# A depthwise convolution block and a graph block on one core: feature copies ahead in SyncE's queue, the norms' chain at other columns, two diagonal copies on GpSimd

### Which function is being tuned?

```
y     = affine(conv1x1(x1, fc1))                    # per window: 64 nodes of 24 channels
xn    = y / max(norm(y), 1e-12)
dist  = sq - 2 xn xn^T + sq^T
idx   = top_k(-dist, 9)                             # the node itself and 8 neighbours
feat  = concat(x_i, x_j - x_i)
h     = max over the 9 neighbours of gelu(affine(feat @ ew^T))
out   = affine(conv1x1(h, fc2)) + x1
```

### What does the change do?

SP's loop issues y2 first, then a tile of x1 that lies one iteration further ahead, then the output and the residual. y2 goes in 8 transfers: group 3, which all three node-term products need, is broadcast. `x1_d` gets 128 rows, so that a store and a load of a tile are one transfer each; a residual load is four transfers. The node terms start at the end of column 0. `norm` runs first in column 0 on PE, `norms` ahead of DVE's second gather; all seven `turn_norm` stand in column 1 and both `take_norm` at its end; `square_xa` moves to the end of column 2. The half-squares run earlier in column 3; the second half of fc2 is split over columns 4 and 5. Of the four diagonal copies ACT keeps two, one in column 2 and one in column 3, and GpSimd makes two, from yb and rnt, behind that column's one-hots. After each it waits for its end.

```diff
-        x1_d = nc.dram_tensor("x1_d", (NI, G, 2 * C, L), F32, kind="Internal").ap()
+        x1_d = nc.dram_tensor("x1_d", (NI, 128, 2, L), F32, kind="Internal").ap()
...
-        QS_AT = (((), ()), ((0,), (1,)), ((2,), (3,)), ((), ()), ((), (4,)), ((), ()), ((), (5,)))
+        QS_AT = (((), (0,)), ((1,), (2,)), ((3,), (4,)), ((), ()), ((), ()), ((), ()), ((), (5,)))
...
             def store_x1(i, b):
                 sp.wait_ge(x1_dn, 2 * (i + 1))
-                for g in range(G):
-                    sp.dma_start(x1_d[i, g, :, :].rearrange("(u c) l -> c u l", u=2),
-                                 x1o[32 * g:32 * g + C, 2 * b:2 * b + 2, :]).then_inc(x1_out[b], 16)
+                sp.dma_start(x1_d[i, :, :, :], x1o[:, 2 * b:2 * b + 2, :]).then_inc(x1_out[b], 16)
...
-                for g in range(G):
-                    sp.dma_start(x1t[32 * g:32 * g + C, b, :, :],
-                                 x1_d[i, g, :, :].rearrange("(u c) l -> c u l", u=2)).then_inc(x1t_in[b], 16)
+                sp.dma_start(x1t[:, b, :, :], x1_d[i, :, :, :]).then_inc(x1t_in[b], 16)
...
                 sp.wait_ge(s["y_done"], 2 * (i + 1))
-                for t in range(T):
-                    for blk in range(4):
-                        g, u = (t, 3)[blk // 2], blk % 2
-                        sp.dma_start(y2[32 * blk:32 * blk + 32, b, t, :, :], yb[32 * g:32 * g + 32, b, u, :, :]
+                for u in range(2):
+                    for t in range(T):
+                        sp.dma_start(y2[32 * u:32 * u + 32, b, t, :, :], yb[32 * t:32 * t + 32, b, u, :, :]
                                      ).then_inc(y2_in[b], 16)
+                    sp.dma_start(y2[64 + 32 * u:96 + 32 * u, b, :, :, :].rearrange("c t w i -> c t (w i)"),
+                                 yb[96:128, b, u, :, :].rearrange("c w i -> c (w i)").unsqueeze(1).broadcast_to([32, T, L])
+                                 ).then_inc(y2_in[b], 16)
...
+                rows = x1_d[i, :, :, :].rearrange("(gp h c) u l -> h u c gp l", gp=2, h=2)
                 for h in range(2):
-                    sp.dma_start(x1r[64 * h:64 * h + 2 * C, b, :, :],
-                                 x1_d[i, h:G:2, :, :].rearrange("g p l -> p g l")).then_inc(x1r_in[b], 16)
+                    for u in range(2):
+                        sp.dma_start(x1r[64 * h + C * u:64 * h + C * (u + 1), b, :, :], rows[h, u, 0:C, :, :]
+                                     ).then_inc(x1r_in[b], 16)
...
-            with sp.Fori(0, NI // 2 - 2) as j:
+            load_iter(3, 1)
+            load_y2(2, 0)
+            load_iter(4, 0)
+            with sp.Fori(0, NI // 2 - 3) as j:
                 for b in range(2):
-                    load_iter(2 * j + (b + 3), 1 - b)
-                    load_y2(2 * j + (b + 2), b)
+                    load_y2(2 * j + (b + 3), 1 - b)
+                    load_iter(2 * j + (b + 5), 1 - b)
                     store_iter(2 * j + b, b)
                     load_res(2 * j + (b + 2), b)
...
+            def spread_xa(i, b, g):
+
+                pool.wait_ge(s["xa_done"], 2 * (i + 1))
+                at_least(pool, s["dist_mm"], WX * (i - 1))
+                nc.gpsimd.tensor_tensor(xam[32 * g:32 * g + 32, b, :, :, g, :], rnt[32 * g:32 * g + 32, :, :, :],
+                                        yb[32 * g:32 * g + 32, b, :, :, :].rearrange("p u w i -> p w u i"), ALU.mult
+                                        ).then_inc(s["xam_pool"], 1)
+                pool.wait_ge(s["xam_pool"], 2 * i + (g - 1))
...
+                if ahead1 and pre and wx in (2, 3):
+                    pool.wait_ge(s["onehot_done"], n + 2)
+                    if wx == 3:
+                        pool.wait_ge(s["addq_done"], n)
+                    spread_xa(i + 1, (b + 1) % 2, wx)
...
-                if pre and wx == 2:
-                    take_norm(i + 1, 1)
...
-                if pre and wx == 2:
-                    square_xa(i + 1, (b + 1) % 2)
...
+                if pre and wx == 2:
+                    square_xa(i + 1, (b + 1) % 2)
                 if pre and wx in (2, 3):
-                    for g in (2 * wx - 4, 2 * wx - 3):
-                        spread_xa(i + 1, (b + 1) % 2, g)
+                    spread_xa(i + 1, (b + 1) % 2, wx - 2)
                 if pre and wx == 1:
-                    take_norm(i + 1, 0)
+                    for h in range(2):
+                        take_norm(i + 1, h)
...
+                if pre and wx == 0:
+                    norms(i + 1)
                 if pre and wx == 1:
                     spread_norm(i + 1)
...
-                if pre and wx == 0:
-                    norms(i + 1)
...
-                if pre and wx == 2:
-                    turn_norm(i + 1, (4,))
+                if pre and wx == 0:
+                    norm(i + 1)
                 if pre and wx == 3:
                     halfsq(i + 1, bn, 0, 0)
...
-                if pre and wx == 0:
-                    norm(i + 1)
-                if pre and wx == 2:
-                    turn_norm(i + 1, (5, 6))
                 if pre and wx == 3:
                     halfsq(i + 1, bn, 0, 1)
+                    halfsq(i + 1, bn, 1, 0)
                 if post and wx == 4:
                     fc2(i - 1, bn, 0)
+                if post and wx == 5:
+                    fc2(i - 1, bn, 1, (1,))
...
                 if pre and wx == 1:
-                    turn_norm(i + 1, (0, 1, 2, 3))
+                    turn_norm(i + 1, range(WX))
                 if pre and wx == 3:
-                    halfsq(i + 1, bn, 1, 0)
+                    halfsq(i + 1, bn, 1, 1)
+                if post and wx == 4:
+                    fc2(i - 1, bn, 1, (0,))
                 if post and wx == 5:
-                    fc2(i - 1, bn, 1)
+                    fc2(i - 1, bn, 1, (2,))
...
-                if pre and wx == 3:
-                    halfsq(i + 1, bn, 1, 1)
```

More of the change, by code:

```diff
@@ L169, in build @@
                      "half_mm", "xb_done", "xam_done", "dist_mm", "p_mm", "hi_done", "res1_mm", "mid_done", "res2_mm", "lo_done", "t8_done",
-                     "mark_done", "mt_mm", "mts_done", "slot_mm", "slot_done", "onehot_done", "gat_mm",
+                     "mark_done", "xam_pool", "mt_mm", "mts_done", "slot_mm", "slot_done", "onehot_done", "gat_mm",
                      "red_done", "qs_mm", "qs_done", "addq_done",
@@ L300, in _ @@
             for b in range(2):
-                sp.wait_ge(x1_out[b], 16 * G * (NI // 2 - 1))
+                sp.wait_ge(x1_out[b], 16 * (NI // 2 - 1))
                 sp.wait_ge(ctr_d, NSTEP - 2 + 2 * b)
@@ L310, in _ @@
             for b in range(2):
-                sp.wait_ge(x1_out[b], 16 * G * (NI // 2))
-            with sp.Fori(0, NI // 2 - 2) as j:
+                sp.wait_ge(x1_out[b], 16 * (NI // 2))
+            load_iter(3, 1)
+            load_y2(2, 0)
+            load_iter(4, 0)
+            with sp.Fori(0, NI // 2 - 3) as j:
                 for b in range(2):
-                    load_iter(2 * j + (b + 3), 1 - b)
-                    load_y2(2 * j + (b + 2), b)
+                    load_y2(2 * j + (b + 3), 1 - b)
+                    load_iter(2 * j + (b + 5), 1 - b)
                     store_iter(2 * j + b, b)
                     load_res(2 * j + (b + 2), b)
+            load_y2(NI - 3, 1)
             load_iter(NI - 1, 1)
+            store_iter(NI - 6, 0)
+            load_res(NI - 4, 0)
+            load_y2(NI - 2, 0)
+            store_iter(NI - 5, 1)
+            load_res(NI - 3, 1)
+            load_y2(NI - 1, 1)
             for b in range(2):
-                load_y2(NI - 2 + b, b)
                 store_iter(NI - 4 + b, b)
@@ L406, in _ @@
                 scale_y(0, 0, k)
+            for g in (2, 3):
+                spread_xa(0, 0, g)
             for n in range(3 * WX):
@@ L587, in _ @@
                 take_xb(0, 0, u)
-            for g in range(G):
+            for g in range(2):
                 spread_xa(0, 0, g)
@@ L707, in residual @@
                 dve.wait_ge(x_in[r % NBUF // 2], 16 * G * (old + 1))
-                at_least(dve, x1_out[r % NBUF // 2], 16 * G * old)
+                at_least(dve, x1_out[r % NBUF // 2], 16 * old)
                 nc.vector.scalar_tensor_tensor(x1o[:, r % NBUF, :], bank[:, 6 + r % 2, 0:L], b2s[:, 0:1],
@@ L955, in fc1 @@
                 if u == 0:
-                    pe.wait_ge(x1t_in[b], 64 * (old + 1))
+                    pe.wait_ge(x1t_in[b], 16 * (old + 1))
                 at_least(pe, s["fc2_out"], 2 * (i - 2) + (u - 1))
@@ L987, in halfsq, with fc2 @@
                        ).then_inc(s["half_mm"], 1)
-            def fc2(i, b, gp):
+            def fc2(i, b, gp, ts=None):
                 if gp == 0:
@@ L993, in fc2 @@
                     at_least(pe, s["xb_done"], 2 * (min(i + 3, NI) if isinstance(i, int) else i + 3))
-                for t in range(2 + gp):
+                for t in ts or range(2 + gp):
                     last = mm(bank[:, 6 + gp, 0:L], f2[:, 2 * gp + t, :],
```

(8 more changed lines are left out.)

2 lines of the change are left out of this document (1 added, 1 removed).

### What did one profiled run look like?

The page is one execution under the profiler, slowest core; times in us unless marked ns, Lnnn a source line. Parts: engine busy times, 40 slices in busy tenths (PEclk is TensorE's granted clock), DMA queues, the critical chain, the costliest instruction groups (busy, mean ns, idle before and its releaser), DMA issues.

```text
span 2187.2 us, 49786 instructions
## 1 busy us (share of the span) xinstructions
PE 1919.6 (88%) x16042; PEld 899.0 (41%) x16042; DVE 1521.0 (70%) x5840; ACT 1113.3 (51%) x2630; POOL 643.8 (29%) x407
## 2 busy tenths in 40 slices
PE   6998999999788898898888888888888888889886
PEld 2444555555333343343433333434343433434332
DVE  4222222222398889788888888888888888888897
ACT  0012444444465556565555555555555555656563
POOL 3002444444122322222222232222222222223232
PEclk9997999999799989899999999999999899989999
DMA  7872333333201111110111111111111111111010
GB/s 142 148 147 68 83 85 83 85 81 80 57 14 33 33 34 29 29 27 21 29 33 34 33 33 33 34 33 33 33 33 33 34 33 31 28 25 28 23 38 14
DMA packets 161305, 105.54 MB, mean 48 GB/s; under 512 B 120640, under 2 KB 158272, under 8 KB 160960
## 3 DMA queue, kind: packets, MB, share of 16 engines
q1 hardware_dynamic: 161088, 102.63, 20.5%
HBM read 54.40 MB, written 28.90 MB: 38 GB/s over the span
## 4 chain that ended last, share of the span: by engine, by line
PE 45%; issue 25%; ACT 12%; DVE 9%; POOL 6%; SPq 1%; DMA 1%; POOLq 0%; DVEq 0%; ACTq 0%
PE bank L867 7%; PE bank L1063 6%; PE bank L918 6%; PE bank L995 5%; ACT xam L494 4%; DVE red L783 4%; PE bank L926 4%; PE bank L892 3%; POOL hq L369 3%; POOL rn L361 2%; PE bank L1034 2%; ACT pb L510 2%; PE bank L1018 2%; PE bank L901 2%; DVE onehot L770 2%
## 5 line engine op out<-in xcount | busy, mean ns | idle before, releaser
L783 DVE TENSOR_REDUCE red<-bank 128x64 f32<-128x512 f32 x1176 | 751.6, 679 | 221.1 <-PE bank L1063 202.7
L510 ACT CAST pb<-bank 64x192 bf16<-64x192 f32 x1176 | 367.6, 313 | 391.7 <-PE bank L1034 361.5
L1063 PE MATMUL bank<-onehot,pb 128*32 128x512 bf16 x7056 | 517.3, 401 | 4.6 <-DVE red L783 4.0
L369 POOL TENSOR_TENSOR hq<-red,arena 128x384 f32<-128x384 f32 x196 | 201.8, 1029 | 548.5 <-DVE red L783 537.8
L350 POOL TENSOR_TENSOR rs<-ve,mhalf 112x16 f32<-112x16 f32 x56 | 162.4, 2899 | 351.6 <-DVE ve L689 351.6
L770 DVE TENSOR_SCALAR onehot<-slot 128x256 bf16<-128x256 bf16 x1568 | 244.2, 227 | 0.0
L1004 PE MATMUL bank<-arena,wqs 128*128 128x448 f32 x336 | 174.9, 605 | 55.3 <-DMA arena<-yb 51.6
L1063 PEld LDWEIGHTS bank<-onehot,pb 128*32 128x32 bf16 x7056 | 137.3, 97 | 183.4 <-issue 84.6
L361 POOL TENSOR_TENSOR rn<-nv,mhalf 128x28 f32<-128x28 f32 x28 | 135.9, 4854 | 219.3 <-DVE nv L742 219.3
L867 PE MATMUL bank<-arena,toep 120*120 120x448 f32 x384 | 161.6, 582 | 21.4 <-DVE arena L621 21.4
L1034 PE MATMUL bank<-pb,nidentb 128*128 128x192 bf16 x784 | 139.0, 261 | 38.8 <-ACT pb L510 38.8
(11 more groups left out here) (92 smaller groups left out, 2570.0 us busy)
## 6 DMA issues: line engine op xcount, KB each, us to landing
arena<-yb SPq DMA_DIRECT2D x336, 56.0 KB, 2.0
arena<-in_x SPq DMA_DIRECT2D x24, 392.0 KB
ht<-conv_d SPq DMA_DIRECT2D x112, 84.0 KB
xt<-in_x SPq DMA_DIRECT2D x112, 84.0 KB
x_d<-x1o SPq DMA_DIRECT2D x112, 84.0 KB
ht<-x_d SPq DMA_DIRECT2D x112, 84.0 KB
xt<-x_d SPq DMA_DIRECT2D x56, 168.0 KB, 3.2
out<-x1o SPq DMA_DIRECT2D x112, 84.0 KB, 2.0
```

The costliest lines, as they stand in the source:

```text
L369: nc.gpsimd.tensor_tensor(hq[:, :, :, :], red[:, k, :, :, :], qs[:, b, :, wx, :].unsqueeze(1).broadcast_to([128, 2, T, NN]), ALU.add).then ...
L510: last = nc.scalar.copy(pb[64 * u:64 * u + 64, k, part, :, :, u, :], src[64 * u:64 * u + 64, :, :, :])
L783: nc.vector.tensor_reduce(red[:, k, h, t, :], src, axis=mybir.AxisListType.X, op=op).then_inc(s["red_done"], 1)
L1063: last = mm(bank[32 * q:32 * q + 32, (k + t) % 2, :], pb[:, k, part, g, c, :, :].rearrange("p u o -> p (u o)"), onehot[:, k, g, :, :].rear ...
```

### What were the times without the change?

| what | us |
|---|---|
| median of 3 runs | 2190.81 |
| lowest and highest run | 2185.35, 2200.28 |
| the profiled execution | 2189.12 |
| its span | 2187.2 |
| TensorE busy in the span | 1919.6 |
| VectorE busy | 1521.0 |
| ScalarE busy | 1113.3 |
| GpSimd busy | 643.8 |

### What did the forecast say?

Graph stage: DVE floor 6.54 us per slot, long slots from late y2 or PE's loop jump at low clock. Savings of 99 (odd, iteration 2), 19 (even) and 6 make 124; 2189.1 - 124 = 2065, plus 1.7: 2067; range 2045 to 2095.

### Did it help?

Change in run time: -5.6%.

The changed kernel takes 2069.3 us, median of 4 runs (2068.12 to 2072.91), against 2191.1 us for the one before: 0.9443 of its time, 95% interval 0.9408 to 0.9478. The forecast was 2067. The span of the profiled execution went from 2187.2 to 2066.4, 120.8 us less; the forecast's sum was 124. So the total is right.

A forecast was written before the change was run, and what follows sets the result against it.

The forecast's parts named there:

- What bounds the kernel: Graph stage: slots without extras DVE-bound at 6.54 us; odd column 1 long by waits for DVE's marks and late y2.
- SP's order and eight transfers: Odd column 1: y2 lands at 985, eight microseconds earlier; both PE waits go, 7.75 us, minus 4.95.
- the first rival: Column 0: y2 still ends last, PE waits, clock may fall again in column 1; 2111 us, chance 0.17.
- Column 0, odd, +0.15: Odd column 0 goes from 6.63 to 6.8 us, the norm limit now in the middle of DVE's slot.
- Column 0, even, +1.3: Even column 0, behind PE's loop jump: one more node term 0.9, ACT's uncovered cast 0.4, plus 1.3 us.
- Column 2, +0.2: Column 2: GpSimd has both scaling halves at once, ACT's copy 0.2 later; plus 0.2 us, between nothing and 1.0.
- Two copies on GpSimd: Columns 3 and 4: PE's two waits for ACT go, minus 0.6 and 1.0 us; a GpSimd copy takes 2.1.
- the third rival: GpSimd's diagonal copies much dearer than their length says; 2156 us at 4.81 each, 2275 at 7; chance 0.06.
- the second: GpSimd-DVE lock: each copy comes before DVE's copy and one-hots and holds them 2.1 us; 2180 us, chance 0.08.
- fc2: Column 5: a third of six fc2 matmuls to column 4, a third between subtractions; 8.21 to 6.8, minus 1.4.
- Norms' chain in even iterations: Even iterations: column 1 minus 0.6 us as GpSimd's power starts earlier; what column 3 saves is given to column 2.
- Iterations 0, 1 and 26: These iterations have neither stall and gain about 2 us each, 6 together.

The follow-up runs named there:

- the wide norm: The changed kernel with each norm matmul at the head of column 0 streaming 64 columns instead of 4; 2051.86 us, 0.9371.
- SP's part alone: The kernel before with only SP's new order, the eight y2 transfers and the new scratch layout, compute engines as before; 2110.23 us, 0.964.
- the first two kernels: The kernel before with SP's new order, eight transfers and new scratch layout, 2110.23 us; and with the new order only, 2114.15 us.

### Why the prediction came out right, point by point

The total is right within 3 us, in part by luck: terms that were too good by 24 us and terms that were too low by 21 nearly cancel.

- **What bounds the kernel**: confirmed in the main. SP's order alone takes away PE's wait for y2 and 4.2 us of column 1, with a clock of 1.00 or 0.79 there for 0.68 on average before. That the late y2 started the low clock is not shown: the prediction itself reads the clock as low from the wait for DVE's marks on, and that wait stayed.
- **SP's order and eight transfers**: the issue came as soon as worked out. The landing could only be bounded: no later than the node term, which with the wide norm starts 4.2 us into the slot (4.1 by the step) and does not wait, so the first rival falls. Column 1 went from 12.31 to 6.95, below the 7.75 taken. SP's part alone gives 8.12. Most of the rest is the broadcast of the norms, no longer held by GpSimd's addition; the step had such an effect for the even iterations and left it out for the odd ones. Even iterations gain 2.2 us by SP's part too, which the step held at nothing.
- **Column 0, odd, +0.15**: this step failed, and is the largest error: it is +2.2. The step asked only whether y2 is in time, and put the norm's new place at the middle of DVE's slot. The low clock takes the 2 us: with the wide norm at the same place column 0 is at 6.62 and 1.00. The step had no term for the clock. The first rival had "the clock may fall again", by another cause and in the next column.
- **Column 0, even, +1.3**: +0.9. That "no edit touches" the jump holds; the written-out loop shows what was left there, 29 us.
- **Column 2, +0.2**: -0.84 in the odd iterations, outside the step's bounds (nothing to +1.0) and at the end that only the range had named (0.9 off, both halves of the scaling ahead of DVE's copy). What came is another order: one half ahead, then DVE's burst without a stop, then GpSimd. With the transposes in column 1 the column doesn't lie between its bounds: it is 6.5 us when DVE's run goes first, 7.9 to 8.3 when the addition and the second scaling get in, and 0.3 us decides. In iteration 0 and in one odd iteration of the kernel after it fell to the other side (8.30 and 8.10).
- **Two copies on GpSimd**: 2.108 us, as estimated, so the third rival falls; the second falls too, as the one-hots of columns 3 and 4 kept their length (1.16 and 1.17 us in iteration 7). The cover was as thin as the step said: the addition behind the first copy holds DVE's join of column 3, 0.70 us for 0.34. Odd column 3 got 0.37, not 0.6; how much of the difference is that hold was not isolated. Column 4 got 0.41, not 1.0: the step had both waits of PE for ACT go, and the one for the second half-square stayed, 0.70 of 1.11. That the move is worth 62 us is shown by the kernel without it, other columns' shifts included; the step's 0.6 and 1.0 make 43 in 27 iterations.
- **fc2**: -1.50 for -1.4. Right.
- **Norms' chain in even iterations**: the sum gave columns 2 and 3 nothing together; each lost 0.7, and column 1 lost 1.3 for 0.6. That is most of what the even iterations gained beyond the forecast.
- **Free edits**: twelve or eight transfers made no measurable difference; the residual's four loads are among the edits that the comparison of the first two kernels covers.
- **Iterations 0, 1 and 26**: together 2 us longer, for 6 shorter: columns 3 to 5 gain, column 0 loses 3.6 to 4.3 each to the low clock.

In all, odd iterations gained 6.3 x 12 = 76 (forecast 7.6 each), even ones 3.6 x 11 = 40 (1.7 each), iteration 2 gained 7.6. Against the forecast's terms that is 99 - 83 = 16 too good in the odd ones and iteration 2, 8 too good in the three at the ends, and 40 - 19 = 21 too low in the even ones.

### What carries over to other kernels?

In a queue that issues in order, put the transfer that a compute engine waits for first, and leave others behind it: here that was nearly two thirds of the gain, without touching an engine. A move that is free by waits may not be free by clock: after each move read the granted clock of the stretch into which the work went, not only of the one that it left. Where two engines block one another, order them by a wait instead of trusting 0.3 us, since any later gain upstream can turn that around.

### What was not expected of the hardware?

- The clock fell in a column with no long wait in front: PE was idle 0.65 us, ran `norm` (14 matmuls, 1.73 us), and what followed ran at 0.50 (0.61 over the column), in all 12 odd iterations. With 64 columns streamed per window, the same places and 0.65 us idle, the granted clock stayed at 1.00 in all 12. With the norm at its place of before it fell in five of them (0.71 to 0.87), and with the norm at the head but no node term in that column in four.
- A jump of PE's loop leaves PE idle for 2.5 to 2.9 us, and the stretch behind it runs partly at the lower clock; written out, even column 0 takes 9.12 us for 12.86 on average, and in four of 11 iterations the clock stays at 1.00.
- What contention between GpSimd and DVE costs depends on which gets in first: an addition of 1.00 us takes 2.61 when it meets DVE's join and one-hots, and eight one-hots of 1.18 take 1.96 with one GpSimd instruction in between and 2.79 with two.
